# Transposes of the next normed rows placed behind the third value bank, and the output projection cut in halves in the first and last step

### Which function is being tuned?

```python
x: (4, 1024, 256)    ctx: (4, 77, 256)
qh = layernorm(x) @ Wq + bq           # 16 heads of 16
kh, vh = ctx @ Wk + bk, ctx @ Wv + bv # one head of keys and values, shared
p = softmax(qh @ kh.T / sqrt(16))
x = x + concat_heads(p @ vh) @ Wo + bo
h = relu(layernorm(x) @ W1 + b1)      # 256 -> 1024
x = x + h @ W2 + b2                   # 1024 -> 256
```

### What does the change do?

In every step but the last the transposes of the next block's normed rows stand behind value bank 2 instead of bank 1 (`ROWS_AFTER` is the bank's number, from 0). ScalarE's and VectorE's copies of them (`rows_high`, `rows_low`) move behind bank 2 too, and the copies of the first attention half (`att_high(i, 0)`, `att_low(i, 0)`) behind bank 3. In the first and the last step the output projection is made in two halves of its contraction, each of which waits for its own half of `attT` only, and its four output tiles lie in four banks. In the last step the second half has three eighths of the FFN product of tile 2 ahead of it, and the rest of that product comes later. In the first step the warming matmuls write to `t_ps` once the first sum of `x2` is there.

```diff
@@ -196,7 +196,9 @@
         pieces = w1_pieces + w2_pieces
         EARLY_PIECES = len(pieces) - UNITS // 2
 
-        ROWS_AFTER = 1
+        ROWS_AFTER = 2
+
+        SPLIT_K = 3
 
         SEL_MADE = 3
 
@@ -208,6 +210,12 @@
 
             row, den = (g % 2) * VM + pair * 2 * DH, pair * VM + 2 * DH
             return slice(row, row + 2 * DH), slice(den, den + 2 * DH)
+
+        def block_out(ffn, more, tp):
+
+            if ffn and more:
+                return t_ps[:, tp, :].rearrange("p (t d) -> p t d", d=D)
+            return (t_ps, s_ps[:, 2:4, :] if ffn else g_ps)[tp][:, :, 0:D]
 
         def values_bank(g):
 
@@ -322,6 +330,26 @@
                     out = g_ps[:, t // 2, (t % 2) * D:(t % 2 + 1) * D]
                 mm3(out, hidden_rows,
                     lambda b, k: w2[:, b, k, :], range(FC)).then_inc(y_ps, 1)
+
+            def ffn_out_part(t, lo, hi):
+
+                for k in range(lo, hi):
+                    for a, b in PASSES:
+                        last = nc.tensor.matmul(g_ps[:, t // 2, (t % 2) * D:(t % 2 + 1) * D],
+                                                hT[:, a, k, t * P:(t + 1) * P], w2[:, b, k, :],
+                                                start=(k == 0 and a == b), stop=(k == FC - 1 and b == LO))
+                return last
+
+            def output_half(i, c, ffn):
+
+                eng.wait_ge(att_lo, 2 * i + c + 1)
+                for t in range(NT):
+                    for a, b in PASSES:
+                        last = nc.tensor.matmul(block_out(ffn, False, t // 2)[:, t % 2, :],
+                                                attT[:, a, c, t * P:(t + 1) * P], wo[:, b, c, :],
+                                                start=(c == 0 and a == b), stop=(c == KC - 1 and b == LO))
+                    if c == KC - 1 and t % 2 == 1:
+                        last.then_inc(o_ps, 1)
 
             def transpose_unit(i, k, ffn):
 
@@ -374,22 +402,33 @@
                     if more:
                         ffn_out(1)
                         eng.wait_ge(xnT_lo, 2 * (i + 2))
-                eng.wait_ge(att_lo, 2 * (i + 1))
-                for tp in range(2):
-                    for t in (2 * tp, 2 * tp + 1):
-                        last = mm3(t_ps[:, tp, (t % 2) * D:(t % 2 + 1) * D],
-                                   lambda a, c: attT[:, a, c, t * P:(t + 1) * P],
-                                   lambda b, c: wo[:, b, c, :], range(KC))
-                    last.then_inc(o_ps, 1)
+                    else:
+                        eng.wait_ge(e_done, 8 * (i + 1))
+                        output_half(i, 0, ffn)
+                if not ffn:
+                    output_half(i, 0, ffn)
+                    output_half(i, 1, ffn)
+                elif more:
+                    eng.wait_ge(att_lo, 2 * (i + 1))
+                    for tp in range(2):
+                        for t in (2 * tp, 2 * tp + 1):
+                            last = mm3(block_out(ffn, more, tp)[:, t % 2, :],
+                                       lambda a, c: attT[:, a, c, t * P:(t + 1) * P],
+                                       lambda b, c: wo[:, b, c, :], range(KC))
+                        last.then_inc(o_ps, 1)
+                else:
+                    ffn_out_part(2, 0, SPLIT_K)
+                    output_half(i, 1, ffn)
                 if not ffn:
                     scores_0(i + 1)
-                    keep_warm(WARM_ROWS2)
+                    eng.wait_ge(x2_done, 1)
+                    keep_warm(WARM_ROWS2, t_ps)
                 elif more:
                     queries()
                     ffn_out(2)
                 else:
                     ffn_out(1)
-                    ffn_out(2)
+                    ffn_out_part(2, SPLIT_K, FC).then_inc(y_ps, 1)
                 transpose_rows(xn2, xn2_done, x2nT_ps, i)
                 if ffn and more:
                     scores_0(i + 1)
@@ -517,13 +556,15 @@
                     for pair in range(2):
                         num, den = pair_rows(g, pair)
                         nc.scalar.activation(rden[num, hf, :], s_ps[den, values_bank(g), :], ACT.Ln).then_inc(log_done, 1)
+                    if not more and g == VB - 1:
+                        att_high(i, 0)
                     bank = bank_rows(g)
                     eng.wait_ge(log_done, 8 * i + 2 * (g + 1))
                     nc.scalar.activation(rden[bank, hf, :], rden[bank, hf, :], ACT.Exp, scale=-1.0).then_inc(inv_done, 1)
-                    if g == 2:
-                        att_high(i, 0)
                     if more and g == ROWS_AFTER:
                         rows_high(xnT, xnT_ps, xnT_hi, i + 1)
+                if more:
+                    att_high(i, 0)
                 att_high(i, 1)
                 if more:
                     query_high(i + 1, 0)
@@ -672,10 +713,10 @@
                         nc.vector.tensor_tensor(att[row, g // 2, :],
                                                 s_ps[pair * VM:pair * VM + 2 * DH, values_bank(g), :],
                                                 rden[row, g // 2, :], ALU.mult).then_inc(att_done, 1)
-                    if g == 2:
-                        att_low(i, 0)
                     if more and g == ROWS_AFTER:
                         rows_low(xnT, xnT_hi, xnT_lo, i + 1)
+                    if g == (VB - 1 if more else VB - 2):
+                        att_low(i, 0)
                 att_low(i, 1)
                 if not ffn:
                     query_low(i + 1, (0, 1, 2))
@@ -686,7 +727,7 @@
                 for tp in range(2):
                     eng.wait_ge(o_ps, 2 * i + tp + 1)
                     nc.vector.tensor_tensor(x2[:, 2 * tp:2 * tp + 2, :],
-                                            t_ps[:, tp, :].rearrange("p (t d) -> p t d", d=D),
+                                            block_out(ffn, more, tp),
                                             xb[:, 2 * tp:2 * tp + 2, :], ALU.add).then_inc(x2_done, 1)
                     eng.wait_ge(x2_done, 2 * i + tp + 1)
                     stats(1, x2, i, (2 * tp, 2 * tp + 1))
```

### Where does the old version spend its time?

How to read it: one execution, slowest core, us unless ns; L and a number is a source line. 1 busy time by engine, 2 the same in 40 slices (tenths; PEclk the granted TensorE clock), 3 DMA queues, 4 the chain that set the end, 5 groups by cost and what they waited for, 6 DMA issues and landing times.

```text
span 412.0 us, 7044 instructions
## 1 busy us (share of the span) xinstructions
PE 392.9 (95%) x2514; PEld 318.7 (77%) x2514; DVE 291.2 (71%) x567; ACT 233.3 (57%) x400; POOL 160.7 (39%) x170
## 2 busy tenths in 40 slices
PE   7978799999999999999999999999999999997997
PEld 7864588669984898759984898749985798847887
DVE  4597797488965797497965798487965797455441
ACT  2748716883469446783378445793368544781370
POOL 3663027720385026720386025830295124820120
PEclk9999899999999999999999999999999999998999
DMA  4900001000200001000200002000200000000101
GB/s 122 291 5 2 2 6 47 1 2 25 79 0 2 27 32 46 0 0 25 76 0 0 25 5 72 0 0 25 76 0 0 0 25 27 1 0 2 51 2 51
DMA packets 13303, 11.85 MB, mean 29 GB/s; under 512 B 2739, under 2 KB 13031, under 8 KB 13287
## 3 DMA queue, kind: packets, MB, share of 16 engines
q1 hardware_dynamic: 12743, 11.60, 8.9%
q10 hardware_dynamic: 544, 0.03, 0.1%
HBM read 7.44 MB, written 4.19 MB: 28 GB/s over the span
## 4 chain that ended last, share of the span: by engine, by line
PE 80%; DVE 9%; ACT 6%; DMA 2%; issue 2%; POOL 1%; SPq 0%; ACTq 0%; DVEq 0%; POOLq 0%
PE g_ps L271 39%; PE t_ps L336 7%; PE s_ps L293 7%; PE s_ps L271 7%; PE t_ps L271 7%; PE s_ps L358 7%; PE t_ps L279 4%; DVE s_sub L643 2%; ACT rden L519 2%; DVE y L593 1%; DVE smax L639 1%; DMA ctx_sb<-in_ctx_dram 1%; ACT hT L492 1%; ACT h_f L496 1%; DVE xn L603 1%
## 5 line engine op out<-in xcount | busy, mean ns | idle before, releaser
L271 PE MATMUL g_ps<-x2nT,w 128*128 128x512 f32 x384 | 98.8, 394 | 0.8 <-DVE x2nT L609 0.8
L785 POOL TENSOR_TENSOR hT<-h_f,hT 128x512 fp32r<-128x512 f32 x56 | 72.0, 1287 | 56.2 <-ACT h_f L496 55.1
L271 PEld LDWEIGHTS g_ps<-w,hT 128*128 128x128 f32 x672 | 78.7, 188 | 6.2 <-issue 5.7
L505 ACT ACTIVATE pT<-t_ps 128x640 f32<-128x640 f32 x60 | 42.4, 707 | 69.3 <-PE t_ps L336 68.8
L271 PE MATMUL g_ps<-w,hT 128*128 128x256 f32 x672 | 80.9, 278 | 0.0
L271 PEld LDWEIGHTS g_ps<-x2nT,w 128*128 128x128 f32 x384 | 68.6, 188 | 13.6 <-ACT h_f L496 1.5
L639 DVE TENSOR_REDUCE smax<-s_ps 128x8 f32<-128x616 f32 x64 | 50.9, 795 | 22.2 <-PE s_ps L293 21.5
L358 PE MATMUL s_ps<-pT,v_cur 128*64 128x512 f32 x256 | 58.2, 598 | 0.0
L757 POOL TENSOR_TENSOR xb<-x_sb,bo_bc 128x1024 f32<-128x1024 f32 x8 | 19.1, 2388 | 95.4 <-DVE xn L603 95.4
L643 DVE TENSOR_TENSOR s_sub<-s_ps,smax 128x616 f32<-128x616 f32 x64 | 51.2, 800 | 5.6
L672 DVE TENSOR_TENSOR att<-s_ps,rden 32x512 f32<-32x512 f32 x64 | 43.8, 684 | 12.2 <-ACT rden L522 11.0
(11 more groups left out here) (80 smaller groups left out, 428.6 us busy)
## 6 DMA issues: line engine op xcount, KB each, us to landing
x_sb<-in_x_dram SPq DMA_DIRECT2D x7, 512.0 KB, 3.5
out_dram<-x2b SPq DMA_DIRECT2D x14, 256.0 KB, 2.1
w_raw<-in_L_ffn_W_dram SPq DMA_DIRECT2D x2, 1024.0 KB, 8.4
x_sb<-in_x_dram SPq DMA_DIRECT2D x2, 256.0 KB, 3.1
out_dram<-x2b SPq DMA_DIRECT2D x4, 128.0 KB, 1.7
ctx_sb<-in_ctx_dram SPq DMA_DIRECT2D x1, 308.0 KB
wq_raw<-in_L_xattn_Wq_dram SPq DMA_DIRECT2D x1, 256.0 KB, 4.7
wo_raw<-in_L_xattn_Wo_dram SPq DMA_DIRECT2D x1, 256.0 KB, 5.0
```

Of the source, the lines that this page charges most:

```text
L271: last = nc.tensor.matmul(o, lhs(a, s), rhs(b, s), start=(j == 0), stop=(j == n - 1))
L505: nc.scalar.activation(pT[:, hf, :, t * P:(t + 1) * P], src, ACT.Exp, scale=SCALE).then_inc(e_done, 1)
L785: nc.gpsimd.tensor_tensor(hT[:, LO, k, :], h_f[:, k % 2, :], f(hT[:, HI, k, :]), ALU.subtract).then_inc(h_lo, 1)
```

### What were the times without the change?

| | before |
|---|---|
| median of 3 runs | 414.32 us (412.47 to 415.64) |
| the profiled execution | 413.71 us, its span 412.0 us |
| TensorE matmul (PE) busy | 392.9 us, 95% |
| VectorE (DVE) busy | 291.2 us, 71% |
| ScalarE (ACT) busy | 233.3 us, 57% |
| GpSimd (POOL) busy | 160.7 us, 39% |
| chain of waits, by engine | PE 80%, DVE 9%, ACT 6%, DMA 2%, issue 2%, POOL 1% |
| mean granted TensorE clock | 0.992 of full |

### What was predicted before the run?

The prediction took TensorE (95% busy) to bound the kernel; savings of 4.2 + 3.6 + 1.5 = 9.3 us gave 405.0 us, taken as 405.5 us for small losses, range 403.5 to 409.5 us.

### Faster or slower?

Run time went down by 2.7%.

The changed kernel took 402.87 us (median of 4 runs, 402.56 to 403.47), the kernel before 413.89 us beside it (4 runs): a ratio of 0.9734, 95% interval 0.9693 to 0.9774. A second set of runs of the changed kernel gave 403.77 us (4 runs, 402.09 to 405.25) against 411.86 us (13 runs): a ratio of 0.9821, 0.9785 to 0.9858. The difference between the sets is part of what has to be explained.

What follows compares the result with a forecast made beforehand.

Steps and rivals of the forecast that it cites:

- Middle steps: Six middle steps: with transposes behind the third value bank, each step saves 0.7 us, 4.2 us in all.
- the cap by the attention copy: Middle steps, ahead of the projection: TensorE could save about 1.1 us, but the last attention copy comes only 0.75 us earlier.
- Last step: Projection of the last step: the 2.90 us wait and 1.5 us of slow stretch saved, less some 0.8 us: 3.6 us.
- First step: First step's projection wait of 2.14 us and slow projection: queries start some 1.3 us later, at clock risk; gain 1.5 us.
- The three terms: Savings in the middle steps, last step and first step: 4.2 + 3.6 + 1.5 = 9.3 us.
- for small losses: Whole kernel: the sum gave 405.0 us, and 405.5 us was taken to allow for small losses.
- The way to slower: Six middle steps: two 1.29 us copies delay the last attention copy, projection loses 1.5 us of clock: 6 x 2.8 us.

### Why the prediction missed the time though its mechanism held

The kernel became faster mainly because a middle step became 0.79 us shorter, six times (4.73 us). Two paths meet at the output projection of each such step: TensorE's own, and the chain over ScalarE and VectorE that makes the attention rows. With the transposes behind the third value bank and the copies reordered to match, TensorE's path became 0.97 us shorter and the other 0.79 us, and the shorter saving is what the step got. Neither half of the reorder does it: moving the transposes on TensorE alone brought the last attention copy only 0.14 us earlier and left the step at 46.74 us (46.82 before) and the kernel at 414.1 us against 413.1 us; moving the copies on ScalarE and VectorE alone made that copy 0.60 us later, the step 47.47 us and the kernel 417.26 us; both together, without the projection by halves, gave 46.09 us and 405.55 us. The rest came from the last step (3.06 us) and the first (1.79 us).

- *Middle steps, forecast 0.7 us each, 4.2 us in all.* The mechanism was as forecast, the cap by the attention copy too. TensorE's own saving was 0.97 us and not the forecast 1.1 us, but the cap made that harmless. The cap's size was a little low: the steps gained 0.79 us on average, 4.73 us.
- *Last step, forecast 3.6 us.* It gave 3.06 us. About half was waiting time filled, and the other part was that in this one trace of the kernel before the projection ran at half the clock (4.63 us for 24 matmuls). I took that for a fixed price of the 2.9 us wait. With the reorder alone, whole projection and the same wait, the 24 matmuls took 3.15 us, and the last step then lasted 50.58 us and not 52.06. So the change in this step is worth 1.6 us between traces that both kept the clock, and another 1.5 us against executions that lose it there. Some 0.4 us of the shortfall lie in the last 96 products of the kernel, which are the same in both kernels: they took 11.47 us in this trace and 11.04 us with the middle's order put back, where the last step took 48.57 us.
- *First step, forecast 1.5 us.* It gave 1.79 us. The projection began 0.88 us earlier (13.32 us behind the first value product, 14.20 before) and ran at full clock, where it had taken 4.61 us. The largest part is clock: with unread products in the wait and the projection as late as before, the step took 43.51 us, 1.11 us less. The queries do wait 1.5 us for the later copies, and no clock was lost by it in the two traces of the changed kernel. The reorder and the halves don't add up: with the reorder and a whole projection the step took 42.75 us, with the halves and the old order 43.24 us, with both 42.83 us.
- *The time and its range, 405.5 us and 403.5 to 409.5 us, missed 402.87 us.* This is the step that failed: the way from the sum to the time, and the bound below it. The three terms measured 9.58 us against 9.3, so the sum was 0.3 us low. The 0.5 us put on top "for small losses" had no row behind it and didn't come. The starting time was a median of three runs, 414.32 us, which a fourth run moved to 413.89 us. And the stretch ahead of the first value product was put at nothing either way, with only 2 us below the forecast for all chance together: it took 32.72 us in the trace of the changed kernel and 34.24 us in that of the kernel before. The kernels' medians are 11.0 us apart, 1.4 us more than the terms give, and this stretch is the likely reason, though the other runs have no trace. These four parts, 0.3, 0.5, 0.4 and 1.4 us, make up the 2.6 us between 405.5 and 402.87.
- *Chance in that miss.* The changed kernel run again, unedited, began with 34.09 us, and its four runs had a median of 403.77 us, inside the range. So the 1.5 us at the start aren't the change's, and a lucky first set decided that the range was missed, by 0.6 us. Chance is wider than the 2 us left for it: the 30 runs of the kernel before lie between 410.65 and 415.64 us, median 412.9. In one set of 13 they took 410.65 to 412.31 us at a clock of 0.996 and 412.42 to 414.52 us at 0.987 to 0.992. The two sets of 13 ran on different chips, with medians of 413.1 and 411.86 us, and whether the chip or chance makes these 1.2 us isn't shown. The eight runs of the changed kernel lie between 402.09 and 405.25 us, median 403.3. Of the 2.9 us by which the gain was smaller in the second set, 2.0 us are a faster kernel before and 0.9 us a slower changed kernel, as medians.
- *The way to slower*, that the two copies would delay the last attention copy in the middle steps, did exist: it is what happened when the copies were moved without the transposes, at 0.65 us a step. It didn't come with a loss of clock there: the projection behind the 0.43 us wait took 3.14 us.

What stays open: filling the waits of both ends with unread products brought 0.7 us by medians, in an interval that holds zero, where its trace shows 2.0 us less in those two steps than the one trace of the kernel before. How often an execution loses the clock at each place isn't settled by this few runs.

### What carries over to other kernels?

Where two paths meet at one instruction, work out both before moving anything: a wait taken from one engine is only worth the time that the other path gives up too, and a reorder on one engine has to be matched in the program order of the engines that copy its results. Cut two traces at the same event of each step before explaining a difference: a stretch that the change doesn't touch tells what chance is worth. A slow stretch of TensorE seen in one trace is not a constant of the kernel; take its price as a chance. Centre the forecast on many runs rather than on three, and leave room in the range for what the stretches outside the change do by chance.

### What did the runs show of the hardware that wasn't expected?

After a wait of 2.9 us ahead of the projection of the last step, TensorE ran at the lower of its two clocks (1.2 GHz, the granted clock 0.50 of 2.4 GHz) in two executions (4.63 and 4.40 us for 24 matmuls) and at full clock in two (3.15 and 3.14 us). In the first step the length of the wait didn't decide it either: after 2.14 us ahead of the projection the clock was lower (4.61 us) in the kernel before, and after 2.36 us ahead of the queries it was full (3.08 us for 12 matmuls, and 3.12 us for the projection behind them) with the copies alone moved. The windows of TensorE in the kernel before (us, busy, granted clock, DMA) and in the one with the transposes alone moved:

```profile
372.00:374.00 2.00, 1.14 (x5) 0.72 0.00 0
374.00:376.00 2.00, 2.00 (x11) 0.50 0.03 8
```

```profile
372.00:374.00 2.00, 1.14 (x9) 1.00 0.03 8
374.00:376.00 2.00, 2.00 (x19) 1.00 0.00 0
```

Between 374 and 376 us the first counts 11 matmuls and the second 19, both busy throughout. At the very start the record of the clock doesn't show the lower rate: the kernel before has a granted clock of 1.00 from 7 to 9 us, where its warming products started 0.22 us apart, against 0.12 us in the changed kernel's first trace. And the last 96 products of the kernel, the same in all eight traces, took 11.04 to 11.06 us in four of them and 11.47 us in four, with a granted clock of 1.00 in all; why isn't known.
